# An LSTM step with i's weights stationary, and tanh of c by four one-column activations

## The chip, the cores and the metric

The kernel runs on one core of one Trainium2 chip. The metric is the device time of one execution in microseconds (us); for this kernel it is the median of three runs. Every time below is in us unless ns stands beside it. A core has TensorE (matmuls and weight loads), VectorE, ScalarE, GpSimd, and SyncE, which issues the DMAs. Data lie in SBUF and, as sums of TensorE, in the banks of PSUM.

## The reference

Two recurrent layers run one after the other over a sequence x of 2 x 1024 x 256 (batch, time, units), each with a residual sum. In the first, an LSTM:

```
a = x_t Wx + b + h Wh                  (four gates of 256: i, f, o, g)
c = sigmoid(a_f) * c + sigmoid(a_i) * tanh(a_g)
h = sigmoid(a_o) * tanh(c)
```

The second, on y = x + h, is a layer of spiking units:

```
u = alpha * (u - s) + (1 - alpha) * (y_t W + s V'),   s = (u > 1)
```

with V' the matrix V without its diagonal and alpha clipped. The output is y + s. Both are recurrences of 1024 steps, and each step needs the state of the one before.

## The kernel before, in words

The 256 units lie on 128 partitions in two halves (k = 0, 1) of 4 groups of 32. With a batch of 2, the state of a step is a tile of 128 x 4: two halves by two batch rows. Time goes in chunks of four steps (s = 0 to 3); each engine has its own instruction stream, written out by hand for a chunk and looped, and the engines meet only at semaphores. A wait stands ahead of the instruction that needs it, and all that is queued behind it on that engine waits too. GpSimd, SyncE and the second layer run beside the LSTM, the second layer five steps behind.

A gate is summed in PSUM in one of two ways. `product` (L225) holds h as the stationary operand and streams 64 columns of weights: 16 matmuls, with batch rows on partitions, so that VectorE has to transpose the result in blocks of 32 before it fits the layout of units on partitions. f and i are made so. `product_unit` (L234) holds 32 columns of weights and streams the two columns of h: 32 matmuls, and the result stands with units on partitions at once. g and o are made so. The input part of the gates (x Wx + b) of the next chunk is formed during a chunk (`pe_next`, L280), turned or copied to SBUF, given its bias by GpSimd, and copied by ScalarE into the PSUM bank ahead of the chunk (the `_set` semaphores).

One LSTM step: TensorE (`pe_lstm`, L306) sums f, with one wait for each half of h (h0_ready, h1_ready), then i, g, o; then the second layer's product (rec) and a share of the next chunk's input products. VectorE (`dve_scan`, L362) transposes f (L365) and i (L367). ScalarE (`act_chunk`, L447) takes tanh of f (L468), then tanh of i and g in one activation (L472), of o (L478), and of c in two halves (L482); sigmoids are tanhs of half the argument, with the factors folded into doubled states. VectorE forms (1 + tanh f) c/2 (L389) and then, with a three-element scan for each unit and batch row, c itself (L395, two scans of 128x6, one for each half); `dve_h` (L398) writes the two halves of h (L411); `dve_c` halves c for the next step (L415); `dve_spike` (L338) does the second layer. Extra transpositions of the next chunk's gates and of wy stand ahead of the writes of h.

At the end of a chunk ScalarE seeds the PSUM banks of f (L476), i (L485), g (L489) and o (L492). GpSimd (`pool_chunk`, L550) adds the biases, keeps and forms y, and forms `left`, the threshold less the decayed potential, of the second layer (L518), where one wait names the LSTM's scan_parts.

Of the kernel before, what the change touches and what calls it, by code (L numbers as in the profile page):

```python
# [12 lines left out]
C = 32  # L13
# [20 lines left out]
WARM_UPS, WARM_SEEDS, WARM_TAIL, WARM_COLS = 14, 2, 2, 512  # L34
# [15 lines left out]
BIAS_FI, BIAS_GO, COND, ALPHA = 0, 2 * HB, 2 * HB + 2 * HALVES, 2 * HB + 2 * HALVES + KB  # L50
ALPHA_ROW, SMALL = ALPHA + HALVES, ALPHA + HALVES + HID

def build(nc, x, small, wx, wh, wt, v, eye, noteye, out):
    with ExitStack() as ctx:  # L54
# [42 lines left out]
        c_half = sb("c_half", [128, KB])  # L97
        to = sb("to", [128, KB])


        scan_in = sb("scan_in", [128, 2, HALVES + 1, BATCH, 3])
        scan_line = scan_in[:, :, :, :, :].rearrange("p n k b s -> p (n k b s)")
        add_line, mul_line = (scan_line[:, lo:lo + 3 * KB] for lo in (1, 3 * (KB + BATCH)))
        scan_add, scan_mul = (a.rearrange("p (m s) -> p m s", s=3) for a in (add_line, mul_line))
        ig_tanh = scan_in[:, :, 0:HALVES, :, 2]
# [3 lines left out]
        f_next = sb("f_next", [128, HB])  # L109
        i_next = sb("i_next", [128, HB])  # L110
        g_next = sb("g_next", [128, HALVES, C])
        o_next = sb("o_next", [128, HALVES, C])
# [15 lines left out]
        f_ps, i_ps, o_bank = bank("f_ps"), bank("i_ps"), bank("o_ps")  # L128


        pair_ps = ctx.enter_context(nc.psum_tensor("pair_ps", [128, 2, 512], F32))
        unit_ps, g_bank = pair_ps[:, 0], pair_ps[:, 1]
        it_ps, c_tanh = unit_ps[:, 0:HB], pair_ps[:, :, 2 * HB:2 * HB + BATCH]
        ig_ps = pair_ps[:, :, 0:HB].rearrange("p n (k r) -> p n k r", r=C)
        scan_flat = pair_ps[:, :, HB:HB + 3 * BATCH]
        scan = scan_flat.rearrange("p k (b s) -> p k b s", s=3)[:, :, :, 2]
        g_ps, o_ps = (b[:, 0:HALVES * C].rearrange("p (k r) -> p k r", r=C)[:, :, 0:ROWS] for b in (g_bank, o_bank))
# [50 lines left out]
        i_taken = sem("i_taken")  # L188
# [44 lines left out]

        def product_unit(ps, right, w, gate, cols, start=False):  # L234
            for m in range(HALVES):
                for k in range(HALVES):
                    for j in range(GROUPS):
                        lo = gate + 128 * m + C * j
                        last = nc.tensor.matmul(ps[C * j:C * (j + 1), m, cols], w[:, k, lo:lo + C], right(k),  # L239
                                                start=start and m == 0 and k == 0, stop=k == HALVES - 1,  # L240
                                                skip_group_check=True)
            return last

        def pe_first_seeds(pe):

            pe.wait_ge(x_doubled, CHUNK)
            product(f_ps, ROWS, lambda k: x_seed[:, k, :], wx_sb, True, F).then_inc(first_seeded, 1)
            product(i_ps, ROWS, lambda k: x_seed[:, k, :], wx_sb, True, I).then_inc(first_seeded, 1)
            product_unit(o_ps, lambda k: x_seed[:, k, :], wx_sb, O, slice(0, ROWS), True).then_inc(first_seeded, 1)
            pe.wait_ge(g_doubled, 1)  # L250
            product_unit(g_ps, lambda k: x_seed[:, k, :], wx_sb, G, slice(0, ROWS), True).then_inc(first_seeded, 1)

        def pe_x(ps, gate, halves=range(HALVES)):

# [51 lines left out]
        def pe_lstm(pe, t0, s):  # L306
# [31 lines left out]
        def dve_spike(dve, s, w0, ending, lstm=True):  # L338
# [13 lines left out]
            if lstm and slot != STEPS - 2:  # L352
                dve_c()
# [8 lines left out]
        def dve_scan(dve, s, w0, spiking):  # L362
# [473 lines left out]
```

## Time and profile before

| | us |
|---|---|
| median of three runs (lowest, highest) | 1921.17 (1920.93, 1922.2) |
| the profiled execution | 1921.01 |
| its span | 1919.2 |
| TensorE busy, matmuls | 1792.3 (93%) |
| TensorE busy, weight loads | 1610.1 (84%) |
| VectorE busy | 1747.4 (91%) |
| ScalarE busy | 1042.6 (54%) |
| GpSimd busy | 1043.5 (54%) |

The profiled execution's own time is 1.8 longer than its span. Busy time counts an instruction from its start to its end; instructions overlap on their engine, and the ends of matmuls are modelled, so a high share does not mean that the engine could take nothing more. A line of the profile names the engine, the line of the kernel, the operation, what it writes and reads, and its shapes. A line with a count (x16) is a run of such instructions, merged; its time is from the first's start to the last's end. PEclk is the granted share of TensorE's clock, where 1.00 is 2.4 GHz and 0.50 is 1.2 GHz.

### The profile page before, as it was taken

To read this page: it belongs to the slowest core of one execution; us is meant where nothing else is said; L and a number is where in the kernel's file an instruction comes from. 1 tells how busy PE (TensorE), PEld (TensorE's weight loads), DVE (VectorE), ACT (ScalarE), POOL (GpSimd) and SP (SyncE) were. 2 spreads that over 40 slices of the span, in tenths; PEclk is the share of its full clock that TensorE was granted. 3 is DMA by queue.
4 is the path that set the end of the run, shared out by engine and by line. 5 is a ranking of instruction groups with operands and counts; after the bars stand their busy time and mean duration, and the time that the engine had idled before them with its cause. 6 is when DMAs were issued, how large, how long until landed. Compare 5 with 4: busy or idle time off the path is not lost. (4 is left out here: it accounts for less than half of the span.)

```text
span 1919.2 us, 317895 instructions
## 1 busy us (share of the span) xinstructions
PE 1792.3 (93%) x135384; PEld 1610.1 (84%) x135384; DVE 1747.4 (91%) x12058; ACT 1042.6 (54%) x6660; POOL 1043.5 (54%) x4881
## 2 busy tenths in 40 slices
PE   7999999999999999999999999999999999999998
PEld 6888888888888888888888888888888888888886
DVE  5999999999999999999999999999999999999997
ACT  3555555555555555555555555555555555555554
POOL 4555555555555555555555555555555555555554
PEclk8999999999999999999999999999999999999999
DMA  2000000000000000000000000000000000000000
GB/s 73 3 2 2 2 2 2 2 2 2 2 2 2 2 2 2 2 2 2 2 2 2 2 2 2 2 2 2 2 2 2 2 2 2 2 2 2 2 2 3
DMA packets 74895, 7.76 MB, mean 4 GB/s; under 512 B 73984, under 2 KB 74112, under 8 KB 74624
## 3 DMA queue, kind: packets, MB, share of 16 engines
q1 hardware_dynamic: 74736, 7.38, 2.8%
q10 hardware_dynamic: 144, 0.20, 0.0%
q8 instruction: 6, 0.10, 0.0%
q14 instruction: 9, 0.07, 0.0%
HBM read 5.45 MB, written 2.10 MB: 4 GB/s over the span
## 5 line engine op out<-in xcount | busy, mean ns | idle before, releaser
L229 PE MATMUL f_ps<-wh_sb,h_pad 128*8 128x64 f32 x16384 | 423.0, 220 | 111.7 <-DVE h_pad L411 95.0
L239 PE MATMUL o_ps<-h_pad,wh_sb 128*32 128x2 f32 x32768 | 483.0, 174 | 2.7 <-issue 2.7
L229 PEld LDWEIGHTS f_ps<-wh_sb,h_pad 128*8 128x8 f32 x16384 | 235.9, 88 | 277.0 <-DVE h_pad L411 244.6
L239 PE MATMUL pair_ps<-h_pad,wh_sb 128*32 128x2 f32 x32768 | 464.1, 173 | 0.5 <-ACT pair_ps L489 0.5
L468 ACT ACTIVATE tf<-rec_ps 128x4 f32<-128x4 f32 x1024 | 177.8, 174 | 499.6 <-DVE rec_ps L365 499.6
L229 PE MATMUL rec_ps<-v_sb,spikes 128*2 128x64 f32 x16464 | 418.0, 218 | 7.9 <-DVE spikes L356 4.3
L239 PEld LDWEIGHTS pair_ps<-h_pad,wh_sb 128*32 128x32 f32 x32768 | 420.4, 111 | 0.9 <-ACT pair_ps L489 0.7
L229 PE MATMUL i_ps<-wh_sb,h_pad 128*8 128x64 f32 x16384 | 417.8, 219 | 0.0
L239 PEld LDWEIGHTS o_ps<-h_pad,wh_sb 128*32 128x32 f32 x32768 | 397.4, 108 | 2.9 <-issue 2.9
L395 DVE TENSOR_TENSOR_SCAN pair_ps<-scan_in 128x6 f32<-128x6 f32 x2048 | 273.6, 179 | 56.5 <-ACT scan_in L472 0.9
L411 DVE SCALAR_TENSOR_TENSOR h_pad<-to,pair_ps 128x2 f32<-128x2 f32 x2048 | 255.1, 156 | 46.1 <-ACT pair_ps L482 12.8
L229 PEld LDWEIGHTS i_ps<-wh_sb,h_pad 128*8 128x8 f32 x16384 | 285.6, 90 | 0.0
L365 DVE STREAM_TRANSPOSE rec_ps<-f_ps 128x64 f32<-128x64 f32 x1024 | 271.8, 265 | 12.5 <-PE f_ps L229 6.0
L498 POOL TENSOR_TENSOR decay<-u,a_unit 128x4 f32<-128x4 f32 x1024 | 204.6, 200 | 129.1 <-DVE u L358 129.0
L367 DVE STREAM_TRANSPOSE pair_ps<-i_ps 128x64 f32<-128x64 f32 x1024 | 271.5, 265 | 0.5 <-PE i_ps L229 0.5
L482 ACT ACTIVATE pair_ps<-pair_ps 128x2 f32<-128x2 f32 x2048 | 256.6, 157 | 5.2 <-DVE pair_ps L395 0.3
L333 DVE STREAM_TRANSPOSE rec<-rec_ps 128x64 f32<-128x64 f32 x1024 | 249.4, 244 | 2.1 <-PE rec_ps L229 1.7
L229 PEld LDWEIGHTS rec_ps<-v_sb,spikes 128*2 128x2 f32 x16464 | 230.7, 83 | 10.3 <-DVE spikes L356 5.3
L518 POOL TENSOR_TENSOR left<-left_wy,decay 128x4 f32<-128x4 f32 x768 | 153.6, 200 | 151.1 <-ACT scan_in L472 80.2
L478 ACT ACTIVATE to<-o_ps 128x4 f32<-128x4 f32 x1024 | 177.9, 174 | 83.4 <-PE o_ps L239 3.6
L472 ACT ACTIVATE scan_in<-pair_ps 128x8 f32<-128x8 f32 x1024 | 186.0, 182 | 51.1 <-PE pair_ps L239 1.3
L263 PE MATMUL gi_ps<-wx_sb,x_seed 128*8 128x64 f32 x8192 | 209.9, 220 | 0.0
(87 smaller groups left out, 2499.1 us busy)
## 6 DMA issues: line engine op xcount, KB each, us to landing
x_load<-x SPq DMA_DIRECT2D x257, 8.0 KB, 1.6
out<-out_unit SPq DMA_DIRECT2D x256, 8.0 KB, 1.4
wx_sb<-wx SPq DMA_DIRECT2D x1, 1024.0 KB, 5.1
wh_sb<-wh SPq DMA_DIRECT2D x1, 1024.0 KB, 7.7
eye_sb<-eye SPq DMA_DIRECT2D x1, 256.0 KB, 3.8
v_raw<-v SPq DMA_DIRECT2D x1, 256.0 KB, 3.7
noteye_sb<-noteye SPq DMA_DIRECT2D x1, 256.0 KB, 4.3
wt_raw<-wt SPq DMA_DIRECT2D x1, 256.0 KB, 5.2
```

The lines of the kernel that those rows point to most:

```text
L229: last = nc.tensor.matmul(ps[C * j:C * j + rows, 0:HB], left(k), w[:, k, lo:lo + HB], start=start and k == 0, stop=k == HALVES - 1, skip_g ...
L239: last = nc.tensor.matmul(ps[C * j:C * (j + 1), m, cols], w[:, k, lo:lo + C], right(k), start=start and m == 0 and k == 0, stop=k == HALVE ...
L263: last = nc.tensor.matmul(ps[C * j:C * j + ROWS, 0:HB], x_seed[:, k, :], cols, start=k == 0, stop=k == HALVES - 1, skip_group_check=True)
L333: return nc.vector.transpose(unit.rearrange("p k r -> p (k r)"), ps[:, 0:HALVES * C])
L365: nc.vector.transpose(ft_ps, f_ps[:, 0:HB]).then_inc(ft_ready, 1)
L367: nc.vector.transpose(it_ps, i_ps[:, 0:HB]).then_inc(ig_parts, 1)
L395: nc.vector.tensor_tensor_scan(scan_flat[:, k, :], mul_line[:, lanes], add_line[:, lanes], 0.0, ALU.mult, ALU.add).then_inc(signal, 1)
L411: nc.vector.scalar_tensor_tensor(out=h_of(s + 1, k), in0=gate_o[:, k, :], scalar=1.0, in1=c_tanh[:, k, :], op0=ALU.add, op1=ALU.mult).then ...
L472: nc.scalar.activation(ig_tanh, ig_ps[:, :, :, lo:hi], ACT.Tanh, scale=0.25).then_inc(scan_parts, 1)
L478: nc.scalar.activation(by_half(to[:, :]), o_ps[:, :, lo:hi], ACT.Tanh, scale=0.25).then_inc(h_parts, 1)
L482: nc.scalar.activation(c_tanh[:, k, :], scan[:, k, :], ACT.Tanh, scale=0.5).then_inc(signal, 1)
L498: nc.gpsimd.tensor_tensor(decay[:, :], u[:, :], a_unit[:, :], ALU.mult).then_inc(decay_ready, 1)
```

## The change

i is summed by `product_unit`, as g and o are; its transposition goes, ScalarE takes its tanh by itself ahead of that of f, and VectorE makes (1 + tanh i)/2 of it. o is summed in two halves with a semaphore count for each; half 0 lies in f's bank beside f, and both are seeded by one copy, which now waits for f_next, for o_next and for h0_parts. The tanh of o is taken in halves too. The tanh of c is no longer taken from the scan's result: for each of the four pairs of half and batch row one activation on a single column forms it, with in = tanh g, scale = (1 + tanh i)/2 and bias = (1 + tanh f) c/2, the latter two as per-partition operands in SBUF. One scan over 12 elements (a third entry of 0.5 for each lane) yields c/2 for the next step. VectorE's extra transpositions stand behind that of f; in the third step that of i_next stands ahead of the writes of h. In the fourth step TensorE has two matmuls on zeros behind its other work.

```diff
@@ pe_lstm
-            product(i_ps, ROWS, lambda k: h_left(slot, k, at), wh_sb, False, I).then_inc(i_summed, TICK)
+            product_unit(i_ps, lambda k: h_of(slot)[:, k, :], wh_sb, I, slice(at, at + BATCH)).then_inc(i_parts, 1)
             gate_set(g_set)
-            if s > 0:
-                pe.wait_ge(forget_parts, TICK * t + 1)
-            product_unit(g_ps, lambda k: h_of(slot)[:, k, :], wh_sb, G, slice(at, at + BATCH)).then_inc(ig_parts, 1)
+            product_unit(g_ps, lambda k: h_of(slot)[:, k, :], wh_sb, G, slice(at, at + BATCH)).then_inc(g_summed, TICK)
+            pe.wait_ge(ft_ready, t + 1)
+            product_half(o0_ps, 0, lambda k: h_of(slot)[:, k, :], wh_sb, O, slice(at, at + BATCH)).then_inc(o_summed, 1)
             gate_set(o_set)
-            product_unit(o_ps, lambda k: h_of(slot)[:, k, :], wh_sb, O, slice(at, at + BATCH)).then_inc(o_summed, TICK)
+            product_half(o1_ps, 1, lambda k: h_of(slot)[:, k, :], wh_sb, O, slice(at, at + BATCH)).then_inc(o_summed, 1)
@@ pe_next
+            if s == 3:
+                pe.wait_ge(i_turned, w0 + 2 * CHUNK)
+                pe.wait_ge(g_turned, w0 + 2 * CHUNK)
+                pe_zeros(gi_ps, WARM_LAST)
@@ dve_scan
-            nc.vector.transpose(it_ps, i_ps[:, 0:HB]).then_inc(ig_parts, 1)
...
+            dve.wait_ge(i_parts, t + TICK)
+            nc.vector.tensor_scalar(scan_mul[:, :, 1], ti[:, :], 0.5, 0.5, ALU.mult, ALU.add).then_inc(forget_parts, 1)
+            dve.wait_ge(forget_parts, t + TICK)
+            nc.vector.scalar_tensor_tensor(out=scan_add[:, :, 1], in0=tf[:, :], scalar=1.0, in1=c_half,
+                                           op0=ALU.add, op1=ALU.mult).then_inc(lane_parts, 1)
+            dve.wait_ge(lane_parts, t + TICK)
+            nc.vector.tensor_tensor_scan(scan, scan_mul[:, :, :].rearrange("p m s -> p (m s)"),
+                                         scan_add[:, :, :].rearrange("p m s -> p (m s)"),
+                                         0.0, ALU.mult, ALU.add).then_inc(c_ready, 1)
@@ dve_h
             if s == 2:
+                dve.wait_ge(i_multiplied, w0 + CHUNK)
+                dve.wait_ge(i_set, w0 + CHUNK)
+                turn(i_next[:, :, :], i_seed).then_inc(i_turned, CHUNK)
@@ ScalarE
+        def act_c(k):
+            for b in range(BATCH):
+                m = BATCH * k + b
+                lane = nc.scalar.activation(c_tanh[k][:, b:b + 1], scan_add[:, m, 0:1], ACT.Tanh,
+                                            scale=scan_mul[:, m, 1:2], bias=scan_add[:, m, 1:2])
+            return lane
@@ act_chunk
-                act.wait_ge(ig_parts, TICK * (t + 1))
-                nc.scalar.activation(ig_tanh, ig_ps[:, :, :, lo:hi], ACT.Tanh, scale=0.25).then_inc(scan_parts, 1)
+                act.wait_ge(i_parts, TICK * t + 1)
+                nc.scalar.activation(by_half(ti[:, :]), i_ps[:, :, lo:hi], ACT.Tanh, scale=0.25).then_inc(i_parts, 1)
...
+                act.wait_ge(g_summed, TICK * (t + 1))
+                nc.scalar.activation(by_half(scan_add[:, :, 0]), g_ps[:, :, lo:hi],
+                                     ACT.Tanh, scale=0.25).then_inc(lane_parts, 1)
+                act.wait_ge(o_summed, TICK * t + 1)
+                nc.scalar.activation(to[:, 0:BATCH], o0_ps[:, lo:hi], ACT.Tanh, scale=0.25).then_inc(h0_parts, 1)
+                act.wait_ge(lane_parts, TICK * (t + 1))
+                act_c(0).then_inc(h0_parts, 1)
                 if s == STEPS - 1:
                     act.wait_ge(f_next_ready, w0 + CHUNK)
-                    nc.scalar.activation(f_ps[:, 0:HB], f_next[:, :], ACT.Copy).then_inc(f_set, CHUNK)
+                    act.wait_ge(h0_parts, w0 + CHUNK - 1)
+                    act.wait_ge(o_next_ready, w0 + CHUNK)
+                    nc.scalar.activation(f_ps[:, 0:HB + ROWS], fo_next[:, 0:HB + ROWS], ACT.Copy).then_inc(f_set, CHUNK)
                 act.wait_ge(o_summed, TICK * (t + 1))
-                nc.scalar.activation(by_half(to[:, :]), o_ps[:, :, lo:hi],
-                                     ACT.Tanh, scale=0.25).then_inc(h_parts, 1)
-                for k, (ready, count, signal) in enumerate(((c0_ready, t + 1, h_parts), (c1_parts, TICK * t + 1, c1_parts))):
-                    act.wait_ge(ready, count)
-                    nc.scalar.activation(c_tanh[:, k, :], scan[:, k, :], ACT.Tanh, scale=0.5).then_inc(signal, 1)
+                nc.scalar.activation(to[:, BATCH:KB], o1_ps[:, lo:hi], ACT.Tanh, scale=0.25).then_inc(h1_parts, 1)
+                act_c(1).then_inc(h1_parts, 1)
```

At the chunk's end ScalarE's copies of i, g and o's half 1 wait in addition for h0_ready, h1_ready and h1_parts. On GpSimd the bias of i_next becomes one over 16 elements instead of 64 and stands behind that of g_next; `left` waits for lane_parts where it waited for scan_parts; the bias of o_next stands behind `left`, as before.

## Rows read from the trace of the kernel before

**Rows 1.** The head of the page: span and number of instructions.
```profile
span 1919.2 us, 317895 instructions
```

**Rows 2.** The waits: who waited for whom; total, times, longest.
```profile
PEld f_ps L229 <- DVE h_pad L411: 244.6, 746, 0.6
```

**Rows 3.** The timeline of one step: start, time, engine, instruction.
```profile
1003.60 0.41 PE L229 MATMUL i_ps<-wh_sb,h_pad 128*8 128x64 f32 x16
...
1003.82 0.44 PE L239 MATMUL pair_ps<-h_pad,wh_sb 128*32 128x2 f32 x31
1003.85 0.27 DVE L365 STREAM_TRANSPOSE rec_ps<-f_ps 128x64 f32<-128x64 f32 x1
...
1004.09 0.19 PE L239 MATMUL o_ps<-h_pad,wh_sb 128*32 128x2 f32 x1
...
1004.11 0.45 PE L239 MATMUL o_ps<-h_pad,wh_sb 128*32 128x2 f32 x31
...
1004.15 0.17 ACT L468 ACTIVATE tf<-rec_ps 128x4 f32<-128x4 f32 x1 [0.93 <-DVE rec_ps L365]
...
1004.65 0.17 ACT L478 ACTIVATE to<-o_ps 128x4 f32<-128x4 f32 x1
...
1004.80 0.25 ACT L482 ACTIVATE pair_ps<-pair_ps 128x2 f32<-128x2 f32 x2
1004.99 0.25 DVE L411 SCALAR_TENSOR_TENSOR h_pad<-to,pair_ps 128x2 f32<-128x2 f32 x2
...
1005.20 0.41 PE L229 MATMUL f_ps<-wh_sb,h_pad 128*8 128x64 f32 x16
...
1005.68 0.27 DVE L365 STREAM_TRANSPOSE rec_ps<-f_ps 128x64 f32<-128x64 f32 x1
```

**Rows 4.** The timeline of the chunk, its copies and GpSimd.
```profile
1000.20 0.27 DVE L365 STREAM_TRANSPOSE rec_ps<-f_ps 128x64 f32<-128x64 f32 x1
...
1000.72 0.18 ACT L472 ACTIVATE scan_in<-pair_ps 128x8 f32<-128x8 f32 x1
...
1000.79 0.22 ACT L476 ACTIVATE f_ps<-f_next 128x64 f32<-128x64 f32 x1
...
1000.98 0.20 POOL L518 TENSOR_TENSOR left<-left_wy,decay 128x4 f32<-128x4 f32 x1 [0.19 <-ACT scan_in L472]
...
1001.75 0.19 ACT L489 ACTIVATE pair_ps<-g_next 128x16 f32<-128x16 f32 x1 [0.20 <-DVE c_half L415]
...
1001.91 0.19 ACT L492 ACTIVATE o_ps<-o_next 128x16 f32<-128x16 f32 x1
...
1005.09 0.20 POOL L509 TENSOR_TENSOR left<-rest,wy 128x4 f32<-128x4 f32 x1 [0.17 <-DVE wy L333]
...
1005.24 0.22 POOL L511 TENSOR_TENSOR left_wy<-threshold,wy 128x16 f32<-128x16 f32 x1
...
1007.50 0.27 DVE L365 STREAM_TRANSPOSE rec_ps<-f_ps 128x64 f32<-128x64 f32 x1
```

**Rows 5.** The groups: busy time, mean ns of one, idle before.
```profile
L482 ACT ACTIVATE pair_ps<-pair_ps 128x2 f32<-128x2 f32 x2048 | 256.6, 157 | 5.2 <-DVE pair_ps L395 0.3 <-issue 0.3
```

**Rows 6.** Stretches: length, busy PE, PEld, DVE, ACT, POOL; PEclk, DMA.
```profile
10.30:17.30 7.00, 3.42 (x252) 2.93 (x243) 2.46 (x17) 1.47 (x10) 2.67 (x3) 1.00 0.12 40
17.30:24.10 6.80, 4.80 (x230) 4.62 (x218) 2.53 (x16) 1.56 (x10) 2.21 (x5) 0.50 0.02 5
1000.20:1007.50 7.30, 6.93 (x544) 6.26 (x536) 6.79 (x47) 4.03 (x26) 4.06 (x19) 1.00 0.02 2
```

**Rows 7.** The timeline of TensorE in a stretch with PEclk 0.50.
```profile
22.11 0.66 PE L229 MATMUL f_ps<-wh_sb,h_pad 128*8 128x64 f32 x16
22.53 0.66 PE L229 MATMUL i_ps<-wh_sb,h_pad 128*8 128x64 f32 x16
22.96 0.61 PE L239 MATMUL pair_ps<-h_pad,wh_sb 128*32 128x2 f32 x32
23.40 0.27 PE L239 MATMUL o_ps<-h_pad,wh_sb 128*32 128x2 f32 x7
```

More of the change, by code:

```diff
@@ L96, in build @@
         tf = sb("tf", [128, KB])
-        c_half = sb("c_half", [128, KB])
+        ti = sb("ti", [128, KB])
         to = sb("to", [128, KB])
[L101 to L110, printed above, removed]
+        scan_add = sb("scan_add", [128, KB, 3])
+        scan_mul = sb("scan_mul", [128, KB, 3])
+        fo_next = sb("fo_next", [128, HB + HALVES * C])
+        f_next, o_next = fo_next[:, 0:HB], fo_next[:, HB:].rearrange("p (k r) -> p k r", r=C)
+        i_next = sb("i_next", [128, HALVES, C])
         g_next = sb("g_next", [128, HALVES, C])
-        o_next = sb("o_next", [128, HALVES, C])
         y_new = sb("y_new", [128, HALVES, ROWS])
@@ L126, in build @@
         out_unit = sb("out_unit", [128, HALVES, ROWS])
[L128 to L137, printed above, removed]
+        f_ps, c_bank, o_bank, i_bank, g_bank = (bank(name) for name in ("f_ps", "c_ps", "o_ps", "i_ps", "g_ps"))
+        scan = c_bank[:, 0:3 * KB]
+        scan_c = scan.rearrange("p (m s) -> p m s", s=3)
+        c_half = scan_c[:, :, 2]
+        c_tanh = [b[:, 2 * HB:2 * HB + BATCH] for b in (i_bank, g_bank)]
+        i_ps, g_ps = (b[:, 0:HALVES * C].rearrange("p (k r) -> p k r", r=C)[:, :, 0:ROWS] for b in (i_bank, g_bank))
+        o0_ps, o1_ps = f_ps[:, HB:HB + ROWS], o_bank[:, 0:ROWS]
         rec_ps = bank("rec_ps")
@@ L232, in product, with product_half @@
             return last
-        def product_unit(ps, right, w, gate, cols, start=False):
[L235 to L242, printed above, removed]
+        def product_half(ps, m, right, w, gate, cols, start=False):
+            for k in range(HALVES):
+                for j in range(GROUPS):
+                    lo = gate + 128 * m + C * j
+                    last = nc.tensor.matmul(ps[C * j:C * (j + 1), cols], w[:, k, lo:lo + C], right(k),
+                                            start=start and k == 0, stop=k == HALVES - 1,
+                                            skip_group_check=True)
+            return last
+        def product_unit(ps, right, w, gate, cols, start=False):
+            product_half(ps[:, 0, :], 0, right, w, gate, cols, start)
+            return product_half(ps[:, 1, :], 1, right, w, gate, cols)
         def pe_first_seeds(pe):
@@ L454, in batch_rows @@
                     return unit.rearrange("p (m r) -> p m r", r=C)[:, :, lo:hi]
-                if s == 2:
-                    act.wait_ge(i_set, w0 + CHUNK)
-                    act.wait_ge(i_multiplied, w0 + CHUNK)
-                    nc.scalar.activation(i_next[:, :], i_seed, ACT.Copy).then_inc(i_taken, CHUNK)
                 if s == 3:
@@ L536, in pool_x, with pool_f_bias @@
                                     ALU.mult).then_inc(x_doubled, CHUNK)
-        def pool_rows_bias(pool, rows, n, taken, ready, t0):
+        def pool_f_bias(pool, t0):
             w0 = TICK * t0
-            pool.wait_ge(taken, w0 + 2 * CHUNK)
-            nc.gpsimd.tensor_tensor(rows[:, :], rows[:, :], bias_fi[:, n, :], ALU.add).then_inc(ready, CHUNK)
+            pool.wait_ge(f_taken, w0 + 2 * CHUNK)
+            nc.gpsimd.tensor_tensor(f_next[:, :], f_next[:, :], bias_f[:, :], ALU.add).then_inc(f_next_ready, CHUNK)
         def pool_unit_bias(pool, unit, n, turned, ready, t0):
@@ L569, in pool_chunk @@
             pool_left(pool, 0, t0 - STEPS)
-            if more:
-                pool_rows_bias(pool, i_next, 1, i_taken, i_next_ready, t0)
             pool_decay(pool, t0 - STEPS + 1)
@@ new lines, in _ @@
+            dve.wait_ge(first_seeded, 3)
+            bias_sum(f_ps[:, 0:HB], raw_f, 2.0)
+            bias_sum(o0_ps, raw_half(2, 0), 2.0).then_inc(f_set, CHUNK)
+            bias_sum(i_ps, raw_halves(0), 2.0).then_inc(i_set, CHUNK)
+            bias_sum(o1_ps, raw_half(2, 1), 2.0).then_inc(o_set, CHUNK)
+            dve.wait_ge(first_seeded, 4)
+            dve.wait_ge(g_doubled, 2)
+            bias_sum(g_ps, raw_halves(1), 4.0).then_inc(g_set, CHUNK)
+            dve_f(dve, 0, 0, False)
+            dve_behind_f(dve, 0, False, False, True)
```

175 lines of the change are left out of this document (75 added, 100 removed).

## The prediction

> **What bounds the kernel now.** I read the page's first part, then the waits, then the timeline of one chunk. The shares of the table above, TensorE and VectorE both over 90% of a span of 1919.2 [rows 1], would let one think of throughput; but matmul times overlap. The waits show what the engines stand for: TensorE's weight loads for f wait on the write of h 746 times, 244.6 in total [rows 2], though the engine is nearly always "busy". A time step is a closed chain that goes through three engines, and only its length counts.
>
> The timeline gives the chain [rows 3]. I put zero at the start of f's transposition (1003.85). i's matmuls start at -0.25, g's at -0.03; f's transposition runs 0 to 0.27, and tanh of f starts at 0.30, 0.03 behind it; i is transposed next, and tanh of i and g together runs 0.52 to 0.70 (1000.72 against 1000.20 [rows 4]); the two scans follow; tanh of c starts at 0.95, the second one 0.09 later (two of 157 ns [rows 5] in 0.25); the two writes of h at 1.14 and 1.23; f's next matmuls at 1.35 (so the present ones at 1.35 - 1.83 = -0.48, 0.23 ahead of i's); the next transposition of f at 1.83 (1005.68). The second half of h is as critical as the first: TensorE's first eight matmuls for f take about 0.1, so the second half, 0.09 behind, is taken up just when they are done. From the start of the second write of h to the next transposition it is 1.83 - 1.23 = 0.60, and nothing in the change touches that stretch. So I ask one question: when does the write of h's half 1 start?
>
> A chunk of four steps takes 1007.50 - 1000.20 = 7.30 [rows 3, 4]; 256 of them are 1868.8, and the other 50.4 of the span of 1919.2 are start, end and scattered late steps. The profiled execution's own time is 1921.01, 1.8 over its span, and 0.2 below the median of 1921.17, so I take the sum as it is.
>
> **The change, part by part.** *i as 32 narrow matmuls.* It costs what g costs now: 0.27 from start to start and 0.45 from first start to last end (0.44 for 31 of the 32) [rows 3]. From -0.25, i's sum is complete at 0.20. ScalarE begins 0.09 after o's last matmul ends (1004.56, 1004.65), so tanh of i starts at 0.29. g starts at 0.02, is complete at 0.47 and can be read at 0.56.
> *Tanh of i stands ahead of tanh of f on ScalarE.* f's transposition would release tanh of f at 0.30 as now. Two activations start at least 0.07 apart (1000.72, 1000.79) [rows 4]; so tanh of f runs 0.36 to 0.53, and VectorE's f·c 0.56 to 0.73. Tanh of g runs 0.56 to 0.73.
> *o in halves.* Half 0 now waits for f's transposition (0.27 plus the 0.05 that TensorE takes to wake, from the end of h at 1005.15 to 1005.20): 0.32; 16 matmuls, half of 0.27, and the tail of 0.18 end at 0.63; its tanh starts at 0.72. The first one-column tanh can be issued at 0.79, since lanes are ready at 0.73 + 0.03.
> *Four one-column activations in place of two scans and two activations.* This is the term that decides. Each has two operands per partition more than any activation of the trace: its scale and its bias stand in SBUF. The trace shows none such. From below: they cost nothing, an activation of 0.157 with starts 0.07 apart. From above: each operand costs the time of a further activation that overlaps nothing, 0.17. The nearest row is the start-to-start time of two small ones, 0.09: it is what the engine takes to fetch for one activation before it can take the next, and I take one such fetch for each operand. A lane then blocks the engine for 0.09 + 2 x 0.09 = 0.27 and lasts 0.17 + 0.18 = 0.35.
> The page "ScalarE: Activation LUTs" of the Trainium skill (What ACT_TABLE_LOAD costs) gives 186 ns for an activation with immediates and 93 ns more for each [128,1] pointer, with 93 ns of overlap back to back. The 157 ns of [rows 5] lie below its first figure, and no run here shows the others yet; with its figures (373 ns each, 280 apart) the sum below would end at an estimated 2858.
> ScalarE then goes: lanes at 0.79 and 1.06, tanh of o's half 1 at 1.33, lanes at 1.40 and 1.67, the last done at 2.02. h's half 0 starts at 1.06 + 0.35 + 0.03 = 1.44, half 1 at 2.05. The step becomes 2.05 + 0.60 = 2.65, against 1.83.
> *The last step of a chunk.* The copy that seeds f_ps now carries o's half 0 too, so it waits for o_next_ready, and tanh of o's half 1 and two lanes are queued behind it. GpSimd adds that bias behind left<-left_wy, which waits for the lanes: 0.73 + 0.08 (1000.90 to 1000.98) = 0.81; the bias starts 0.15 later (1005.09, 1005.24) and takes 0.22 [rows 4]: 1.18, and with 0.08 for the wake-up 1.26. The copy is due only at 1.33, so the long lanes cover this wait; it would cost up to 0.3 if they were short. The copy itself holds ScalarE 0.16, as one does at 1001.75 and 1001.91 [rows 4], so this step is 2.65 + 0.16 = 2.81.
> *What lies beside it, at nothing.* VectorE loses i's transposition, one scan and c_half, gains a small tensor_scalar, and has its extra transpositions moved behind f's; it then waits for lanes until 1.44. In the third step i_next is turned (0.27 at most, as f) between the scan and h, until about 1.2: covered by the same 1.44. TensorE in that step starts rec at about 0.68 (it waits for that tensor_scalar now) and with the 32 seed matmuls has three groups of 16 at 0.23, so it ends near 1.4; h's half 0 releases f only at 1.44 + 0.16 + 0.05 = 1.65. The fourth step has two idle matmuls in their place, in front of the same release. At the chunk's end the copies of g and o wait for h's half 1; behind them on ScalarE stands tanh of i, due 0.9 after that write starts, with the copies done in 0.5. If these covers were gone they would cost 0.1 to 0.4 a chunk.
> *Sum.* A chunk is 3 x 2.65 + 2.81 = 10.76; 256 of them 2755; with 50.4 and 1.8 it is 2807. Three starts a step are taken as 0.07 apart where the rows have 0.07 to 0.09; 0.005 more for each is 0.06 a chunk, 15, so I say 2820. The likeliest case's own range is 2750 to 2900.
>
> **The rivals.** *A, the two operands are fetched for free* (behind the activation before). For it: a copy from SBUF and a tanh from PSUM last about the same, 0.19 and 0.18 [rows 4]. Lanes at 0.79 and 0.88, o at 0.97, lanes at 1.04 and 1.13, h's half 1 at 1.33: a step of 1.93. In the last step the copy waits for GpSimd until 1.26 and half 1 starts at 1.78: 2.38. 8.17 a chunk, 2144. With every start 0.07 apart it is 2082. Still slower, for tanh of i has pushed everything back and three activations follow where one did.
> *B, one of the two costs* (or both, half): a step of 2.29, last 2.56, 2466.
> *C, as forecast, and TensorE's clock falls in part of the run.* The granted clock was 0.50 at 17.3 to 24.1, behind 7.0 us in which TensorE was busy 3.42; in the steady chunk it is 6.93 of 7.30 and the clock 1.00 [rows 6]. It will have some 1.7 of work in a mean step of 2.69 (f 0.23, three gates at 0.27, rec 0.23, and 0.2 to 0.45 of seeds), which lies between. At half clock (1.2 GHz) f's matmuls take 0.42 to the next group where they take 0.23, i's 0.43, g's 0.44 [rows 7]; the first lane comes about 0.46 later. Half the steps so, 512 x 0.46 = 236 more, some 3050; all of them 3290. The page "TensorE: Matmul & The Clock Gate" of the Trainium skill (Part 1) has idleness bring the low clock; going by idleness alone there would be none, while the row shows it with the engine half busy.
> *D, no overlap at all between lanes*, 0.43 apart and 0.51 long: 3460.
> *E, faster.* One mechanism: ScalarE starts independent small activations closer together than any two rows show, so that removing scan and transposition pays. Between tanh of i and half 1 of h lie five such starts on the path, and the last step's wait for GpSimd (a step near 2.2) has to be paid back by the other three, which needs them under 1.69: starts about 0.035 apart or less. At 0.03 the steps are 1.68 and the last 2.17, 1895. Against it: no start below 0.07 in the chunk [rows 3, 4]. That the change doesn't do what it says I give nothing: the lanes replace the read of the scan plainly.
>
> **How the numbers follow.** Forecast 0.60, C 0.18, B 0.09, A 0.08, D 0.03, E 0.02. The range reaches over B and C's middle: 2450 to 3100, which leaves out A, D, E and the worst of C, some 0.15. A and E give the low side. A change of 0.2% is about what a measurement of this kernel can tell: faster 0.02, within it 0.01, slower 0.97.
>
> **What would show it.** Four rows of a one-column ACTIVATE, 0.35 long and 0.27 from start to start; tanh of f 0.36 after f's transposition starts rather than 0.30; the writes of h about 0.6 apart instead of 0.09; TensorE waiting for h's half 1 in every step, and its clock at 1.00; ScalarE the busiest after TensorE. Lanes of 0.16 would make it A; a PEclk below 9 in the slices, C; an f transposition less than 1.83 behind the last would make all of it wrong.

## The result, and the profile after

The changed kernel takes 3090.64 us (median of 4 runs, 3087.96 to 3092.22) against 1921.05 for the kernel before on the same chip: a ratio of 1.609, 95% interval 1.606 to 1.611. The forecast was 2820, its range 2450 to 3100. So the sign is right and the time lies at the upper end of the range, 271 over the forecast, where the text had put rival C.

The page first: head, engines, granted clock by slices, shares of the chain, and three groups (out<-in, shape, number | busy in total, mean ns of one | idle before it and its releaser).

```profile
span 3086.2 us, 352773 instructions
...
PE 2831.5 (92%) x152296; PEld 2418.5 (78%) x152296; DVE 1707.3 (55%) x10266; ACT 1990.1 (64%) x10500; POOL 1005.1 (33%) x4882
...
PEclk6666666666666666666666666666666666666666
...
PE 54%; ACT 31%; issue 9%; DVE 5%; DMA 0%; ACTq 0%; POOL 0%; SPq 0%; DVEq 0%; POOLq 0%
...
L445 ACT ACTIVATE i_ps<-scan_add,scan_mul 128x1 f32<-128x1 f32 x2048 | 639.7, 347 | 5.9 <-DVE scan_add L391 2.6
L445 ACT ACTIVATE g_ps<-scan_add,scan_mul 128x1 f32<-128x1 f32 x2048 | 636.9, 346 | 0.0
L388 DVE TENSOR_SCALAR scan_mul<-ti 128x4 f32<-128x4 f32 x1024 | 177.8, 174 | 183.9 <-ACT ti L466 144.6
```

Two things stand in it. The one-column activations, 4096 of them, last 0.347 and take 1276.6 where the tanhs of c took 256.6 [rows 5], more than all that ScalarE's busy time has grown (1990.1 against 1042.6). And every slice has a granted clock of 0.6, where the forecast's likeliest case had 1.00 throughout. The third group is small but will matter: it is the new tensor_scalar of i's gate on VectorE.

The waits (engine, line, waited for: total, times, longest):

```profile
ACT ti L466 <- PE i_ps L234: 782.9, 1024, 2.2
PEld f_ps L224 <- DVE h_pad L410: 602.0, 1419, 0.8
DVE h_pad L410 <- ACT g_ps L445: 503.5, 1024, 1.8
DVE h_pad L410 <- ACT i_ps L445: 483.1, 1024, 1.6
```

TensorE's wait for h, 746 times and 244.6 before [rows 2], has become 602.0; VectorE waits for both halves of tanh of c in each of the 1024 steps. The step is still one closed chain, and it is longer.

Three stretches (length; busy PE, PEld, DVE, ACT, POOL; granted clock; DMA), which answer to [rows 6]:

```profile
1028.50:1035.20 6.70, 5.18 (x355) 3.93 (x344) 3.81 (x24) 4.72 (x25) 1.93 (x9) 1.00 0.02 2
1035.30:1052.20 16.90, 16.59 (x848) 14.73 (x846) 9.36 (x57) 10.74 (x58) 5.81 (x29) 0.50 0.02 1
1060.00:3080.00 2020.00, 1853.25 (x100178) 1584.11 (x100167) 1123.21 (x6753) 1309.88 (x6917) 657.76 (x3212) 0.64 0.02 2
```

The mean of 0.64 is made of stretches at 1.00 (2.4 GHz) and longer ones at 0.50 (1.2 GHz), in turn. Over the whole run 2220 of some 3084 us are at 0.50, which is 72%. The same program does both, with the same work in every chunk of the loop, so steps of each kind can be compared inside one trace. The first part of the timeline below is a step at 1.00, the part behind the second "..." one at 0.50 (start, time, engine, instruction).

```profile
1032.12 0.44 PE L234 MATMUL i_ps<-h_pad,wh_sb 128*32 128x2 f32 x31
...
1032.37 0.27 DVE L366 STREAM_TRANSPOSE rec_ps<-f_ps 128x64 f32<-128x64 f32 x1
1032.66 0.17 ACT L466 ACTIVATE ti<-i_ps 128x4 f32<-128x4 f32 x1 [0.31 <-PE i_ps L234]
1032.73 0.17 ACT L468 ACTIVATE tf<-rec_ps 128x4 f32<-128x4 f32 x1
1032.87 0.17 DVE L388 TENSOR_SCALAR scan_mul<-ti 128x4 f32<-128x4 f32 x1 [0.23 <-ACT ti L466]
1032.96 0.18 ACT L471 ACTIVATE scan_add<-g_ps 128x4 f32<-128x4 f32 x1
1033.08 0.16 DVE L391 SCALAR_TENSOR_TENSOR scan_add<-tf,c_ps 128x4 f32<-128x4 f32 x1
1033.12 0.17 ACT L474 ACTIVATE to<-f_ps 128x2 f32<-128x2 f32 x1
1033.27 0.63 ACT L445 ACTIVATE i_ps<-scan_add,scan_mul 128x1 f32<-128x1 f32 x2
1033.84 0.15 ACT L485 ACTIVATE to<-o_ps 128x2 f32<-128x2 f32 x1
1033.89 0.62 ACT L445 ACTIVATE g_ps<-scan_add,scan_mul 128x1 f32<-128x1 f32 x2
1033.93 0.16 DVE L410 SCALAR_TENSOR_TENSOR h_pad<-to,i_ps 128x2 f32<-128x2 f32 x1 [0.47 <-ACT i_ps L445]
1034.55 0.16 DVE L410 SCALAR_TENSOR_TENSOR h_pad<-to,g_ps 128x2 f32<-128x2 f32 x1 [0.45 <-ACT g_ps L445]
1035.12 0.27 DVE L366 STREAM_TRANSPOSE rec_ps<-f_ps 128x64 f32<-128x64 f32 x1
...
1046.99 0.60 PE L234 MATMUL i_ps<-h_pad,wh_sb 128*32 128x2 f32 x32
1047.28 0.27 DVE L366 STREAM_TRANSPOSE rec_ps<-f_ps 128x64 f32<-128x64 f32 x1
1048.07 0.16 DVE L391 SCALAR_TENSOR_TENSOR scan_add<-tf,c_ps 128x4 f32<-128x4 f32 x1
1048.30 0.17 ACT L474 ACTIVATE to<-f_ps 128x2 f32<-128x2 f32 x1
1048.37 0.62 ACT L445 ACTIVATE i_ps<-scan_add,scan_mul 128x1 f32<-128x1 f32 x2
1049.63 0.16 DVE L410 SCALAR_TENSOR_TENSOR h_pad<-to,g_ps 128x2 f32<-128x2 f32 x1 [0.45 <-ACT g_ps L445]
1050.31 0.27 DVE L366 STREAM_TRANSPOSE rec_ps<-f_ps 128x64 f32<-128x64 f32 x1
```

At 1.00 the step is 1035.12 - 1032.37 = 2.75, at 0.50 it is 1050.31 - 1047.28 = 3.03. The medians over all steps of either kind agree: 2.751, 2.750, 2.762 and 2.889 for the four steps of a chunk at 1.00, and 3.032, 3.029, 3.032 and 3.180 at 0.50. From the transposition of f to the first pair of lanes it is 0.90 at 1.00 (forecast 0.79) and 1.09 at 0.50. The two kinds of step are held by different things there. At 1.00 the lanes start 0.03 behind the end of the product of tanh f and c (1033.08 + 0.16 to 1033.27). At 0.50 that product is done at 1048.23, before tanh of o's half 0 even starts (1048.30), and the lanes stand 0.07 behind that start.

### The profile page after: what moved, and what is told of

Same layout as the page of the kernel before. It is cut to its first block, busy times and chain, and to the rows that moved or that the text cites. A ratio compares the mean times of both kernels' runs of the same rounds, so it can differ in the third digit from the quotient of the medians.

```text
span 3086.2 us, 352773 instructions
## 1 busy us (share of the span) xinstructions
PE 2831.5 (92%) x152296; PEld 2418.5 (78%) x152296; DVE 1707.3 (55%) x10266; ACT 1990.1 (64%) x10500; POOL 1005.1 (33%) x4882
## 4 chain that ended last, share of the span: by engine, by line
PE 54%; ACT 31%; issue 9%; DVE 5%; DMA 0%; ACTq 0%; POOL 0%; SPq 0%; DVEq 0%; POOLq 0%
PE g_ps L234 13%; ACT g_ps L445 12%; PE f_ps L224 12%; PE i_ps L234 12%; ACT i_ps L445 10%; PE f_ps L234 6%; PE yfo_ps L263 6%; DVE h_pad L410 4%; PE rec_ps L224 3%; ACT to L474 3%; ACT to L485 3%; PE o_ps L234 2%; ACT scan_add L471 1%; ACT f_ps L483 1%; DMA wh_sb<-wh 0%
## 5 line engine op out<-in xcount | busy, mean ns | idle before, releaser
L224 PE MATMUL f_ps<-wh_sb,h_pad 128*8 128x64 f32 x16384 | 778.6, 273 | 239.2 <-DVE h_pad L410 199.6
L224 PEld LDWEIGHTS f_ps<-wh_sb,h_pad 128*8 128x8 f32 x16384 | 335.2, 99 | 635.2 <-DVE h_pad L410 602.0
L466 ACT ACTIVATE ti<-i_ps 128x4 f32<-128x4 f32 x1024 | 178.2, 174 | 782.9 <-PE i_ps L234 782.9
L445 ACT ACTIVATE i_ps<-scan_add,scan_mul 128x1 f32<-128x1 f32 x2048 | 639.7, 347 | 5.9 <-DVE scan_add L391 2.6
L445 ACT ACTIVATE g_ps<-scan_add,scan_mul 128x1 f32<-128x1 f32 x2048 | 636.9, 346 | 0.0
L234 PE MATMUL g_ps<-h_pad,wh_sb 128*32 128x2 f32 x32768 | 574.3, 188 | 1.0 <-issue 1.0
L234 PE MATMUL i_ps<-h_pad,wh_sb 128*32 128x2 f32 x32768 | 570.3, 188 | 1.0 <-issue 1.0
L234 PEld LDWEIGHTS i_ps<-h_pad,wh_sb 128*32 128x32 f32 x32768 | 570.0, 145 | 1.0 <-issue 1.0
L234 PEld LDWEIGHTS g_ps<-h_pad,wh_sb 128*32 128x32 f32 x32768 | 522.3, 144 | 1.1 <-issue 1.1
L234 PE MATMUL f_ps<-h_pad,wh_sb 128*32 128x2 f32 x16384 | 376.0, 189 | 1.0 <-issue 1.0
L234 PEld LDWEIGHTS f_ps<-h_pad,wh_sb 128*32 128x32 f32 x16384 | 326.3, 145 | 1.1 <-issue 1.1
```

The costliest lines, as they stand in the source:

```text
L224: last = nc.tensor.matmul(ps[C * j:C * j + rows, 0:HB], left(k), w[:, k, lo:lo + HB], start=start and k == 0, stop=k == HALVES - 1, skip_g ...
L234: last = nc.tensor.matmul(ps[C * j:C * (j + 1), cols], w[:, k, lo:lo + C], right(k), start=start and k == 0, stop=k == HALVES - 1, skip_gr ...
L445: lane = nc.scalar.activation(c_tanh[k][:, b:b + 1], scan_add[:, m, 0:1], ACT.Tanh, scale=scan_mul[:, m, 1:2], bias=scan_add[:, m, 1:2])
L466: nc.scalar.activation(by_half(ti[:, :]), i_ps[:, :, lo:hi], ACT.Tanh, scale=0.25).then_inc(i_parts, 1)
```

## The experiments

All are edits of the changed kernel, each timed beside the kernel before on the same chip; the times are medians of two runs, which lie within 0.2% of each other (0.5% in split). "Lane" is a one-column activation of tanh of c; times inside a step count from the start of f's transposition, and are medians over the steps at a granted clock of 1.00.

### Is the rest of the 3091 TensorE's clock?

**warm** gives TensorE something to do in every step, at a place where it waits anyway; **cold** takes away the two idle matmuls that the change has in the fourth step.

```diff
+for i in range(2):    # warm: in pe_rec, ahead of rec's product
+    nc.tensor.matmul(rec_ps[0:C, 128:512], idle_bf[:, 0:C], idle_bf[:, 0:384], start=True, stop=True,
+                     skip_group_check=True)
-WARM_UPS, WARM_SEEDS, WARM_LAST, WARM_TAIL, WARM_COLS = 14, 2, 2, 2, 512
+WARM_UPS, WARM_SEEDS, WARM_LAST, WARM_TAIL, WARM_COLS = 14, 2, 0, 2, 512    # cold
```

> The changed kernel with two idle bf16 matmuls of 384 columns into unused columns of rec's bank ahead of rec in every step. Theory: the changed kernel's steps are 2.75 (last of a chunk 2.89) at full clock and 3.03 (3.18) at half, and what is over 2905 is the clock's; with the clock at 1.00 throughout a chunk is 3 x 2.75 + 2.89 = 11.14, 256 of them 2852, with the 52 around them 2904. Rival (the low clock costs nothing, TensorE has slack, and the long steps come from elsewhere): 3090 or more, with the clock at 1.00. Second rival (the idle matmuls do not lift the clock): 3090 and a clock near 0.64.

> The changed kernel without its two idle matmuls in the fourth step. Theory: they are what gives the clock back for part of the run; without them nearly all steps are at half clock, 3 x 3.03 + 3.18 = 12.27 a chunk, 3193, mean clock near 0.5. Rival (they only fill time and the clock would be the same): 3090 and 0.64, or a little less time.

The granted clock by slices, on the page of warm:

```profile
PEclk8999999999999999999999999999999999999999
```

and on the page of cold:

```profile
PEclk6556656566555655566556556565565566555556
```

Warm: 2896.63, 1.508 (1.504 to 1.512), expected 2904. Its steps are 2.752, 2.749, 2.763 and 2.890, to a few nanoseconds those that the changed kernel has at 1.00 anyway; so the added matmuls cost the chain nothing and did one thing, they kept the clock up. The clock is worth 3090.6 - 2896.6 = 194. The other way to the same number: 2220 us at 0.50 are some 724 steps of 3.07 on the average, and each is 0.28 longer, 203.

Cold: 3126.45, 1.628 (1.623 to 1.632), with 2620 of 3121 us at 0.50. Its steps are the same two kinds (2.76 and 2.90; 3.03 and 3.18); only the share has moved. The expectation of 3193 had asked for a clock of 0.5 throughout, and missed. Even here TensorE is at 2.4 GHz for a sixth of the run. What decides the share beyond "the less TensorE has to do, the more of the run is at 1.2 GHz" these two runs do not tell.

### What does a lane's operand cost?

```diff
 nc.scalar.activation(c_tanh[k][:, b:b + 1], scan_add[:, m, 0:1], ACT.Tanh,
-                     scale=scan_mul[:, m, 1:2], bias=scan_add[:, m, 1:2])
+                     scale=0.5)                                      # imm
+                     scale=scan_mul[:, m, 1:2])                      # scalewarm
+                     scale=0.5, bias=scan_add[:, m, 1:2])            # biaswarm
```

Each of the three leaves out of tanh of c what it does not read; the waits ahead of the lanes are the same in all.

> The changed kernel with the four one-column activations taking the immediate scale 0.5 and no bias, so that the sums of f and i are left out of tanh of c. Theory (each operand from SBUF costs about 0.09 of the engine's issue and of the duration, two of them for each of four activations): duration 0.18, starts 0.09 apart, step about 2.0, last 2.45, 8.5 a chunk, near 2220, with the clock at or near 1.00. Rival (a one-column activation from SBUF is dear by itself, whatever its operands): rows of 0.35 and about 2900 to 3090 as now.

> The one-column activations with the scale from SBUF but no bias (the sum of f is left out of tanh of c), with the two idle matmuls in every step that hold the clock at 1.00. With immediates alone the step was 2.02 and the last of a chunk 2.51. Theory (each operand costs 0.09 on its own): rows of 0.25 to 0.27, 0.185 apart, a step of 2.02 + 4 x 0.09 = 2.38, last 2.51 + 2 x 0.09 = 2.69, 9.83 a chunk, 2516 and 52 around them, 2568. Rival (the scale is what costs, 0.18, and a bias comes with it): rows of 0.35, 2900. Rival (the bias alone costs): rows of 0.17, about 2230.

> As the run before, with the bias from SBUF and the immediate scale 0.5 (the factor of i is left out). Theory: the same 2568, rows of 0.25 to 0.27. Rivals: 2900 or 2230, the other way round.

The lanes' group of half 0, in imm:

```profile
L445 ACT ACTIVATE i_ps<-scan_add 128x1 f32<-128x1 f32 x2048 | 271.5, 165 | 10.0 <-DVE scan_add L391 3.8
```

in scalewarm:

```profile
L449 ACT ACTIVATE i_ps<-scan_add,scan_mul 128x1 f32<-128x1 f32 x2048 | 457.6, 255 | 10.3 <-DVE scan_add L395 4.1
```

and in biaswarm:

```profile
L449 ACT ACTIVATE i_ps<-scan_add 128x1 f32<-128x1 f32 x2048 | 457.1, 255 | 10.0 <-DVE scan_add L395 3.8
```

| | us | ratio (95%) | lane | start to start | step, last step |
|---|---|---|---|---|---|
| both operands, warm | 2896.63 | 1.508 (1.504 to 1.512) | 0.347 | 0.28 | 2.75, 2.89 |
| scale only, scalewarm | 2561.09 | 1.333 (1.330 to 1.337) | 0.255 | 0.19 | 2.38, 2.69 |
| bias only, biaswarm | 2561.51 | 1.334 (1.330 to 1.338) | 0.255 | 0.19 | 2.38, 2.69 |
| none, imm | 2260.67 | 1.177 (1.173 to 1.180) | 0.165 | 0.09 | 2.02, 2.51 |

Each operand per partition adds 0.09 to the duration (165, 255, 347) and as much to the time until the next one starts (half 1's pair: 0.093, 0.185, 0.277), and it is the same for scale and bias. Both expectations of 2568 were met within 7. In a step with four lanes on the path that is 4 x 0.09 = 0.36 for one operand, and 2.75 - 2.38 = 0.37 was measured. The last step gains only 0.20: in scalewarm the copy of f and o's seed starts at 1.42, behind GpSimd's bias, which ends at 1.31. The cover that the prediction names (lanes until 1.33) is gone there. In imm it is the same, copy at 1.42, and that is why its last step is 0.49 longer than its others. The steps account for 17 of the 41 by which imm is above its expected 2220 (8.57 a chunk against 8.5). Imm has no matmuls added and spends 113 us at 0.50, which makes some 20 more; so its total is a little high beside the three that hold the clock, while its steps are not.

### One half or both?

```diff
 def act_c(k):
+    if k == 1:      # half0warm: half 1 alone; scan: both halves
+        return nc.scalar.activation(c_tanh[k], scan_c[:, BATCH * k:BATCH * (k + 1), 1], ACT.Tanh)
+# and a wait for c_ready ahead of it; half0warm has warm's two matmuls, scan has not
```

> Half 0's tanh of c by two one-column activations as in the change, half 1's by one activation of two columns that reads the scan; clock held at 1.00 by idle matmuls. Theory: the two lanes of half 1 are worth about two starts of 0.28 and their longer duration; with half 0's at 0.90 and 1.19, tanh of o at 1.47, tanh of c at 1.54, h's half 1 starts at 1.73: a step of 2.31, last 2.47, 9.40 a chunk, 2459, so 438 less than all four lanes at the same clock (2897). Rival (half 1's lanes are hidden behind something else): 2850 or more.

> The changed kernel with tanh of c taken from the scan's result again, two activations of two columns with immediates in place of the four lanes; all else of the change stays. Theory: the lanes' operands are worth nearly all of the loss, what is left is tanh of i ahead of f, the shared count and the copy that waits for GpSimd: scan at 0.90, first tanh of c at 1.12, second 1.28, h's half 1 at 1.47, a step of 2.05, last 2.43 with the copy's wait, 8.6 a chunk, 2250, clock 1.00 or a little less. Rival (the i and o parts of the change are a gain by themselves): under 1921.

half0warm: 2459.37, 1.281 (1.277 to 1.285), expected 2459. scan: 2245.96, 1.169 (1.166 to 1.173), expected 2250; its clock is 0.98 without any help. So of 2896.6 - 2246.0 = 651, half 1's two lanes cost 437 and half 0's two another 213. Half 1's pair is worth 0.46 in an ordinary step (2.75 to 2.29); half 0's only 0.25 (2.29 to 2.04; 2.08 in the second step), since tanh of c then waits for the scan, and nearly nothing in the last step (2.44 to 2.42), since taking it away uncovers the copy. That half0warm met its expectation to the microsecond is luck: its chunk is 9.31 and not 9.40, 23 less, and as much is added outside the ordinary steps. Where ScalarE's loop of eight chunks begins anew its step is some 0.9 longer (0.15 in warm); the cause of that is open. By the steps alone half 1's pair is worth some 470 and half 0's some 190. One chunk's last step in scan (timeline):

```profile
1003.25 0.20 POOL L517 TENSOR_TENSOR left<-left_wy,decay 128x4 f32<-128x4 f32 x1 [0.41 <-DVE scan_add L391]
...
1003.40 0.21 POOL L545 TENSOR_TENSOR fo_next<-fo_next,bias_unit 128x16 f32<-128x16 f32 x1
1003.43 0.16 ACT L443 ACTIVATE i_ps<-c_ps 128x2 f32<-128x2 f32 x1 [0.21 <-DVE c_ps L395]
1003.73 0.23 ACT L479 ACTIVATE f_ps<-fo_next 128x72 f32<-128x72 f32 x1
```

Tanh of c starts at 1003.43, but the copy behind it only at 1003.73, 0.12 after GpSimd's bias ended (1003.61).

### A wait that the forecast had not seen

The timeline of the changed kernel at 1.00 has the product of tanh f and c at 1033.08 although tanh of f is done at 1032.90. It waits for forget_parts, a count that tanh of f and the tensor_scalar of i's gate raise together, so it waits for both. **split** and **split4warm** give tanh of f a count of its own.

```diff
-dve.wait_ge(forget_parts, t + TICK)
+dve.wait_ge(tf_parts, t + TICK)     # split: tanh of f adds 2, and ScalarE waits for forget_parts before the lanes
+dve.wait_ge(tf_parts, t + 1)        # split4warm: tanh of f adds 1, the scan 1; no wait added; warm's matmuls
```

> The changed kernel in which VectorE's (1 + tanh f) c/2 waits for tanh of f alone, on a semaphore of its own, and not also for its own (1 + tanh i)/2, which shares the count in the changed kernel. Theory (this shared count is the 0.11 by which the first lane comes later than forecast, 0.90 against 0.79): the first lane at about 0.81, a step 0.08 shorter, 60 to 90 less than 3090 unless the clock moves. Rival (the first lane is bound by tanh of o's half 0, which starts at 0.74): no change.

> The run that held the clock (2897), and VectorE's (1 + tanh f) c/2 waits for tanh of f alone; this time no wait and no increment by two is added on ScalarE (the scan gives the second count). In the run called split the first lane came at 0.895 although that product was done at 0.80, two short waits having been added on ScalarE. Theory (the shared count makes the first lane late; without it tanh of o's half 0, started at 0.74, bounds it): first lane at 0.81 to 0.83 instead of 0.90, 0.07 to 0.09 a step, 2805 to 2825. Rival (something else holds the lane at 0.90): 2897.

split: 3109.48, 1.619 (1.610 to 1.629), no gain. Tanh of f comes at 0.43 instead of 0.38, and one thing more is seen on ScalarE in its timeline:

```profile
1006.49 0.17 ACT L475 ACTIVATE to<-f_ps 128x2 f32<-128x2 f32 x1
1006.66 0.63 ACT L446 ACTIVATE i_ps<-scan_add,scan_mul 128x1 f32<-128x1 f32 x2
```

Its product is done at 0.80, yet the lanes stand 0.17 (median 0.15) behind tanh of o and come at 0.895, where they were. The trace shows what stands there. ScalarE has two semaphore instructions of its own in every step of split (line, operation, count: shortest, median and longest in ns), one on the line of the wait ahead of tanh of f, one on that of the second wait ahead of the lanes; the changed kernel and split4warm have neither:

```profile
L468 ACTq EVENT_SEMAPHORE  x1024: 17/17/17, 10.8 to 3098.3; - x171
L478 ACTq EVENT_SEMAPHORE  x1024: 17/17/17, 13.0 to 3098.9; - x171
```

So at 1.00 the added wait and the larger increment ate what the edit gave. At 0.50, 73% of split's time, there was nothing to gain: the lanes come at 1.09 with the shared count and without it, behind tanh of o. As a test of the missed wait split decided nothing, so split4warm was built without either addition and at full clock:

```profile
1002.83 0.27 DVE L370 STREAM_TRANSPOSE rec_ps<-f_ps 128x64 f32<-128x64 f32 x1
...
1003.42 0.16 DVE L395 SCALAR_TENSOR_TENSOR scan_add<-tf,c_ps 128x4 f32<-128x4 f32 x1
...
1003.57 0.17 ACT L478 ACTIVATE to<-f_ps 128x2 f32<-128x2 f32 x1
...
1003.64 0.62 ACT L449 ACTIVATE i_ps<-scan_add,scan_mul 128x1 f32<-128x1 f32 x2
```

2795.02, 1.455 (1.451 to 1.459), 10 below the expected 2805 to 2825. The product starts at 0.60 and the first lane at 0.81 (1003.64 - 1002.83), 0.07 behind tanh of o; steps 2.655, 2.654, 2.679, 2.779. Compared with warm, which differs in this alone (TensorE's wait ahead of rec, which named the same count, moves with it), the shared count costs 102, 0.10 a step. These steps are close to the forecast's own 2.65 and 2.81. This price holds at full clock; in the changed kernel as it ran, the shared count is on the path only in the 28% of the time that is at 1.00.

### How far does the arrangement get without lanes?

**scanpool** is scan with GpSimd's bias ahead of its product for left. **scanbest** adds the split count and puts tanh of o's half 1 ahead of tanh of c, both tanh of c next to each other, and the copy behind them.

```diff
 pool_decay(pool, t0 - STEPS + 2)
-pool_left(pool, 2, t0 - STEPS + 2, more)
 if more:
     pool_unit_bias(pool, o_next, 2, o_turned, o_next_ready, t0)
+pool_left(pool, 2, t0 - STEPS + 2, more)
...
-act.wait_ge(lane_parts, TICK * (t + 1))                             # scanbest from here
+act.wait_ge(o_summed, TICK * (t + 1))
+nc.scalar.activation(to[:, BATCH:KB], o1_ps[:, lo:hi], ACT.Tanh, scale=0.25).then_inc(h1_parts, 1)
+act.wait_ge(tf_parts, TICK * (t + 1))
 act_c(0).then_inc(h0_parts, 1)
+act_c(1).then_inc(h1_parts, 1)
```

> The run called scan (2246) with GpSimd's bias of o_next moved ahead of left, so that the copy into f_ps no longer waits behind the wait for the lanes. Theory: the copy starts at 1.21 in the last step instead of 1.42, h's half 1 at 1.64 instead of 1.84, that step 2.21 instead of 2.42: 256 x 0.21 = 54 less, 2192. Rival (the copy waits for VectorE's turn of o, not for GpSimd's queue): 2246.

> The run scanpool, with the wait of (1 + tanh f) c/2 for tanh of f alone, tanh of o's half 1 ahead of tanh of c, and the copy into f_ps behind it. It is the best that I can make of i with stationary weights. Theory (what i's 32 matmuls cost stays: g is read at 0.58 where i and g together were at 0.52, and the scan starts at 0.79 instead of 0.74): h's half 1 at 1.30, step 1.88, last 1.94, 7.62 a chunk, near 2003, still 4% over 1921. Rival (without i's transposition the chain is shorter than before): under 1921.

scanpool: 2204.68, 1.148 (1.145 to 1.151), 41 less than scan where 54 were expected. The bias now ends at 0.85, but the copy starts at 1.29 and not at 1.21: it stands 0.17 behind the start of tanh of c although all that its three waits name is there. That the waits take this time is argued and was not tested; in scanbest the same copy with the same waits starts 0.10 behind the activation ahead of it.

scanbest: 2017.94, 1.051 (1.048 to 1.054), expected 2003. Its timeline:

```profile
1001.23 0.27 DVE L366 STREAM_TRANSPOSE rec_ps<-f_ps 128x64 f32<-128x64 f32 x1
...
1001.81 0.18 ACT L467 ACTIVATE scan_add<-g_ps 128x4 f32<-128x4 f32 x1
...
1002.02 0.19 DVE L395 TENSOR_TENSOR_SCAN c_ps<-scan_mul,scan_add 128x12 f32<-128x12 f32 x1
...
1002.24 0.16 ACT L443 ACTIVATE i_ps<-c_ps 128x2 f32<-128x2 f32 x1
1002.31 0.15 ACT L443 ACTIVATE g_ps<-c_ps 128x2 f32<-128x2 f32 x1
...
1003.12 0.27 DVE L366 STREAM_TRANSPOSE rec_ps<-f_ps 128x64 f32<-128x64 f32 x1
```

The step is 1.89 (medians 1.897, last step 2.026) against 1.83 before [rows 3]. Tanh of g starts at 0.58 here, where one activation took i and g together at 0.52 [rows 4], and tanh of c at 1.01 instead of 0.95. The best arrangement found for i's stationary weights still loses 5% to the kernel before; no version found here beats it.

## Why the prediction was right, and where it was not

**The metric of a closed chain: right.** The question "when does the write of h's half 1 start?" gives the step of each of these kernels. h to the next f was taken as 0.60; it measured 0.577 in the changed kernel and 0.62 in scanbest.

**The lanes: right.** This was the term without a row. 0.27 from start to start and 0.35 long were forecast, 0.277 and 0.347 measured; the writes of h are 0.61 apart as said. The price of 0.09 for each operand, chosen out of a range of 0 to 0.17, is shown by the series 165, 255, 347. It was chosen because two small activations start 0.09 apart [rows 3, 5], as what the engine takes to fetch for the next one. No run shows that an operand is such a fetch, and the engine does start two activations 0.05 apart; so that the two numbers agree is in part luck. With that, rivals A, B and D are out. The kernel that A describes is imm, and it took 2261 where A was worked out at 2144; most of these 117 is the missed wait of the next paragraph (its first lane, too, comes at 0.90 and not at 0.79). The page "ScalarE: Activation LUTs" of the Trainium skill (What ACT_TABLE_LOAD costs) has 93 ns for each such pointer, and the runs agree (90 and 92). Its fixed part of 186 ns does not hold for this shape: 165 was measured.

**"Gains a small tensor_scalar", at nothing: wrong, 102.** The part on what lies beside VectorE's work booked that instruction as covered, and put the product of tanh f and c at 0.56 behind tanh of f alone. The code makes the product wait for a count of both, and the tensor_scalar runs 0.50 to 0.67: the product came at 0.70 to 0.86 and the first lane at 0.90. split4warm shows it. At full clock the forecast of 2820 therefore should be held against warm's 2897; without this wait, 2795, it would have been 25 too high (11 of which is the 50 put down for start, end and late steps, where warm has 2894.8 - 256 x 11.154 = 39, and most of the rest the 15 added for the starts on ScalarE).

**The clock: the likeliest case was wrong, 194.** Rival C happened, with a chance of 0.18. The sum's case had the clock at 1.00; the share of time at 0.50 was 72%, where C took half the steps. The rows to see it were there: [rows 6] show 0.50 behind a stretch with TensorE busy half the time, and the forecast itself worked out 1.7 of work in 2.69 (its own terms add up to 1.5 to 1.7). Nothing in these rows bears out 0.60 for the full clock against 0.18. The size was off as well: 0.46 a step was taken, 0.28 measured. 0.19 of it falls ahead of the first lane and 0.10 behind h's half 1. Half of the 0.18 between them is f: the forecast had charged its whole group at the slow rate, 0.19 more, and 0.10 is seen, for h's halves are 0.61 apart now, so the first half's matmuls are done by the time the second is written. The other half is the shared count: what it costs at 1.00 is hidden at 0.50. Held against split4warm's 2.65, a step at 0.50 is 0.38 longer. C's 3050 came near 3091 by luck: the base was 77 too low and the share too low, the price too high. By idleness alone, as the prediction took it from the page "TensorE: Matmul & The Clock Gate" of the Trainium skill (Part 1), there would have been no low clock; the runs disagree with that reading, since TensorE's longest wait for h is 0.8 and it works in every step. Further on, the same part of that page of the Trainium skill tells of a loop in which short pauses of TensorE between groups of matmuls make the clock go to and fro; the prediction did not draw on it, and the trace agrees: TensorE never stands still for more than 0.42, and 72% of the time is at 0.50.

**The last step: right.** 2.889 - 2.75 = 0.14 for the copy, 0.16 forecast; GpSimd's bias ends at 1.30, where 1.18 was forecast, and the copy could have started some 0.12 behind it (as in scan), at 1.41 and not at 1.26; the lanes hold it until 1.46. So the cover held by 0.05, where the forecast had 0.07. The warning that shorter lanes would uncover it came true in imm, scalewarm and scan.

**The faster rival E: out.** It wanted starts 0.035 apart; 0.05 is the least seen here. Not even scanbest, with neither lanes nor the late copy, gets to 1921.

The sum of what is shown: 1921 before; 97 for all that scanbest keeps of the change (i's 32 matmuls and its own tanh, o in halves, the one scan, the larger copy), not taken apart; 228 for the shared count, the half-wise order on ScalarE and GpSimd's late bias (2246 - 2018); 651 for the four lanes in place of the scan (with warm, 2897); 194 for the clock: 3091. The 228 is one difference of three edits; 41 of it is GpSimd's bias (scanpool), and how much of the other 187 is the count and how much the order was not taken apart without lanes. The terms also depend on the order in which they are taken: the 194 for the clock are what it costs with the shared count in place, and without that count it would cost more, 0.38 instead of 0.28 for each slow step.

## What to carry to other kernels

An activation with a scale and a bias per partition pays for each of them every time it is issued (0.09 each, measured here at one column): two activations of two columns on a result that VectorE had formed were cheaper than four of one column that formed it themselves, by 651 in all. When an instruction is added beside a chain, read which counts it raises: everything that waits for that count waits for it too. A price on such a chain is a price at one clock: what is on the path at 1.00 may be covered at 0.50. And when a change makes a chain longer while TensorE's work in it stays the same, look at the granted clock that the profile shows behind stretches of the same busy share, and give the low clock the chance that these rows bear out.

## What was not expected of the hardware

TensorE's clock went to and fro between 2.4 and 1.2 GHz in a steady loop without any long pause (0.64 on the mean; between 60 and 3000 its matmuls and weight loads never pause for more than 0.42). Two idle matmuls of 384 columns in each step removed that at no cost to the chain (2897 against 3091); two of 512 columns in one step of four were worth 36 (3126 without them).

Small activations can start closer together than any row of before showed: tanh of o's half 1 at 1.471, the next lane at 1.523, 0.052 later, with no wait between them (0.07 was the least in [rows 4]). A wait that stands alone, or an increment of 2 instead of 1, goes with 0.05 to 0.08 more between two activations (split: tanh of f at 0.43 for 0.38, the lanes 0.15 behind tanh of o where split4warm has 0.07). The trace of split has a semaphore instruction of 17 ns at either place, which split4warm has not; that it is these that take the 0.05 to 0.08 was not tested one by one.
